# Output projection by seven block products, with weight sums formed during gate and up

## The diff under test

The output projection becomes a seven-product block product too, of 8 matmuls each, on sums of the transposed og block; both products of a group share the tiles for the sums of activations. The order of the 14 products in a group is new, ScalarE copies three more partial values in a group, and VectorE forms four more sums and adds three more partials. x for the residual has two tiles instead of four. Ten weight sums are needed instead of five. VectorE makes them in steps 33 to 47 of gate and up; four of them (s2, s5, p2, p5) pass through the tile `stage` to DRAM and are read back at the seam. The down weights and the output weights load earlier.

In the first stage the layer norm takes the first tiles in other sets, the v products of unit 0 alternate with the transposes, x tiles 4 and 5 wait for the first weights, the weights of head 1 load one unit later, tiles 8 to 11 are normalised over two chunks, and in the last unit the state update moves ahead. The scratch area for software DMA is halved and SBUF offsets move by its size.

```diff
-    if u == 2:
-        return [12, 13, 14, 15]
...
-FIRST = ((0, 1, 0), (1, 1, 1), (2, 2, 2), (4, 2, 4), (6, 2, 6), (8, 4, 8))
+FIRST = ((0, 2, 0), (2, 2, 2), (4, 2, 4), (6, 2, 6), (8, 2, 8), (10, 2, 10), (12, 4, 12))
...
-        return [[], [], [], [8, 9, 10, 11]][c]
+        return [[], [], [8, 9], [10, 11]][c]
...
-        return [tiles[0:1], tiles[1:3], tiles[3:4], []][c]
+        return [[12, 13], [14, 15], [], []][c]
...
+STAGED = ((33, "s2", 0), (34, "s2", 3072), (37, "s5", 0), (38, "s5", 3072), (43, "p2", 0), (44, "p5", 0))
...
-    nc = bass.Bass("TRN2", target_bir_lowering=False)
+    nc = bass.Bass("TRN2", target_bir_lowering=False, dynamic_dma_scratch_size=8192)
...
+    hb = [sb("hb0", 24 * 256, BF16, 195), sb("hb1", 24 * 256, BF16, 88)]
+    ogT = [sb("ogT0", 16 * 256, BF16, 44), sb("ogT1", 16 * 256, BF16, 100)]
...
+    m_ca, m_adc, m_e = sb("mca", 12 * 128, BF16, 123), sb("madc", 12 * 128, BF16, 126), sb("me", 12 * 128, BF16, 151)
+    xo = [sb("xo0", D, F32, 108), sb("xo1", D, F32, 112)]
...
+    capW = {1: sb("capW1", 512, F32, 116), 2: sb("capW2", 512, F32, 118), 3: sb("capW3", 512, F32, 86)}
+    fs11 = sb("fs11", 512, F32, 62)
...
-    cX, cY, cZ, cW = bank[0], bank[1], bank[2], bank[4:8]
+    cX, cY, cZ = bank[0], bank[1], bank[2]
+    oX, oY, oZ = bank[4], bank[5], bank[6]
...
+            sy.wait_ge(sWv[0], 16)
...
+                for n, (at, name, c0) in enumerate(STAGED):
+                    if at == i:
+                        w = 3072 if name[0] == "s" else 4096
+                        sy.wait_ge(sSg, n + 1)
+                        sy.dma_start(out=sum_d[name][:, c0:c0 + w], in_=stage[:, 0:w]).then_inc(sSgD, 16)
...
+                    sy.wait_ge(sSgD, 16 * len(STAGED))
+                    sy.wait_ge(sV[3], NS)
+                    sy.dma_start(out=s2[:, :], in_=sum_d["s2"][:, :]).then_inc(sBk["s2"], 16)
                     sy.wait_ge(sV[6], NS)
                     load_ogT(0)
+                    sy.dma_start(out=s5[:, :], in_=sum_d["s5"][:, :]).then_inc(sBk["s5"], 16)
+                    sy.dma_start(out=p2[:, :], in_=sum_d["p2"][:, :]).then_inc(sBk["p2"], 16)
...
-                    load_xo(0)
-                    load_xo(1)
+            load_xo(0)
+            load_xo(1)
             load_ogT(1)
-            load_xo(2)
-            load_xo(3)
...
+            sy.dma_start(out=p5[:, :], in_=sum_d["p5"][:, :]).then_inc(sBk["p5"], 16)
...
+                for t in range(2):
+
+                    ca, cb = ((21, 11), (12, 22))[t]
+                    if t == 1 and g + 2 < NGRP:
+                        sy.wait_ge(sD[6], g + 1)
+                        sy.dma_start(out=hb[g % 2][:, :], in_=h_d[g + 2, :, :]).then_inc(sHb[g % 2], 16)
+                    sy.wait_ge(sOu[ca], g + 1)
+                    sy.wait_ge(sOu[cb], g + 1)
+                    i = 2 * g + t
+                    sy.dma_start(out=out_d[i * 128:(i + 1) * 128, :], in_=xo[t][:, :]).then_inc(sOuD[t], 16)
...
+                    sy.wait_ge(sW[6], g + 1)
+                    load_ogT(g + 2)
+                if g + 1 < NGRP:
+                    for t in range(2):
+                        sy.wait_ge(sOuD[t], 16 * (g + 1))
+                        load_xo(2 * g + 2 + t)
...
-                for h, at in ((1, 2), (2, 12), (3, 16)):
+                for h, at in ((1, 3), (2, 12), (3, 16)):
...
-                        g.wait_ge(sP, 12 * at + 6)
+                        g.wait_ge(sP, 12 * at + 1)
...
-                    if u == at + 1:
-                        g.wait_ge(sP, 12 * at + 12)
...
+                        g.wait_ge(sP, 12 * u + 4)
                         load_v(h)
-                        g.wait_ge(sP, 12 * at + 18)
+                        g.wait_ge(sP, 12 * u + 7)
...
-                if 13 <= q < 19:
-                    n, r = ((("22", r22), ("11", r11), ("21", r21))[(q - 13) // 2])
-                    half = slice(3072 * ((q - 13) % 2), 3072 * ((q - 13) % 2) + 3072)
+                if q in (6, 13, 14, 15, 16, 17):
+                    n, r, h = {6: ("21", r21, 0), 13: ("21", r21, 1), 14: ("22", r22, 0), 15: ("22", r22, 1),
+                               16: ("11", r11, 0), 17: ("11", r11, 1)}[q]
+                    half = slice(3072 * h, 3072 * h + 3072)
...
-                if 15 <= q < 23:
+                if 13 <= q < 21:
...
-                        g.tensor_scalar(out=wo[k][:, :], in0=wof[b][:, :], scalar1=gnt[:, k % 4:k % 4 + 1], scalar2=1.0,
-                                        op0=ALU.mult, op1=ALU.mult).then_inc(sWoS, 1)
+                        for n in range(2):
+                            o = ((o11, o12), (o21, o22))[k // 8][n]
+                            ins = g.tensor_scalar(out=o[:, (k % 8) * 512:(k % 8) * 512 + 512], in0=wof[b][:, n * 512:(n + 1) * 512],
+                                                  scalar1=gnt[:, k % 4:k % 4 + 1], scalar2=1.0, op0=ALU.mult, op1=ALU.mult)
+                        ins.then_inc(sWoS, 1)
...
-            for i in range(4):
+            for i in (0, 2):
                 tile_transposes(i)
-            for c in range(4):
-                proj(0, "v", c)
+                tile_transposes(i + 1)
+                proj(0, "v", i)
+                proj(0, "v", i + 1)
...
+                    if u == NU:
+                        update(u - 1, c)
...
-                    if u >= 1:
+                    if 1 <= u < NU:
...
+            def outproj(g, m, ps, first):
+                w = {1: p1, 2: p2, 3: o11, 4: o22, 5: p5, 6: o12, 7: o21}[m]
+                y = ogT[g % 2]
+                for k in range(8):
+                    t0 = k * 256
+                    lhs = {1: m_adc[:, k * 128:(k + 1) * 128], 3: m_e[:, k * 128:(k + 1) * 128], 4: m_ca[:, k * 128:(k + 1) * 128],
+                           2: y[:, t0:t0 + 128], 6: y[:, t0 + 128:t0 + 256],
+                           5: y[:, 2048 + t0:2048 + t0 + 128], 7: y[:, 2048 + t0 + 128:2048 + t0 + 256]}[m]
+                    ins = te.matmul(ps[:, :], lhs, w[:, k * 512:(k + 1) * 512], start=(first and k == 0), stop=(k == 7), skip_group_check=True)
+                ins.then_inc(sW[m], 1)
...
-                down(g, 2, cZ, True, True)
+                down(g, 2, cZ, True)
+                te.wait_ge(sCC[2], g + 1)
+                down(g, 7, cX, False)
+                te.wait_ge(sHo, 4 * g + 1)
                 if g == 0:
                     te.wait_ge(sWoS, 16)
-                    te.wait_ge(sMul[11], NS - 1)
-                te.wait_ge(sOT[g % 2], 16 * (g // 2 + 1))
-                outproj(g, 0)
-                if g == 0:
...
                     te.wait_ge(sMul[11], NS)
                     te.wait_ge(sAU22, NS)
-                outproj(g, 1)
+                else:
+                    te.wait_ge(sTm[11], g)
+                outproj(g, 4, oX, True)
+                if g == 0:
+                    te.wait_ge(sBk["s5"], 16)
                 te.wait_ge(sCC[3], g + 1)
-                down(g, 5, cX, False, True)
+                down(g, 5, cX, False)
+                te.wait_ge(sHo, 4 * g + 4)
+                if g >= 1:
+                    te.wait_ge(sAW22, g)
+                outproj(g, 3, oY, True)
                 if g == 0:
-                    te.wait_ge(sDs, 5)
+                    te.wait_ge(sDs, 6)
+                te.wait_ge(sCW[1], g + 1)
+                outproj(g, 1, oX, False)
+                if g == 0:
+                    te.wait_ge(sBk["p2"], 16)
+                else:
+                    te.wait_ge(sAW21, g)
+                outproj(g, 2, oZ, True)
+                te.wait_ge(sCW[2], g + 1)
+                outproj(g, 7, oX, False)
                 te.wait_ge(sAC[12], g + 1)
-                down(g, 6, cY, False, True)
-                outproj(g, 2)
-                outproj(g, 3)
+                down(g, 6, cY, False)
+                if g == 0:
+                    te.wait_ge(sBk["p5"], 16)
+                te.wait_ge(sCW[3], g + 1)
+                outproj(g, 5, oX, False)
+                te.wait_ge(sAW, g + 1)
+                outproj(g, 6, oY, False)
...
+                        state(u - 1, c)
...
-                    if u >= 1:
+                    if 1 <= u < NU:
...
+            def cap_out(g, m):
+                sc.wait_ge(sW[{1: 4, 2: 1, 3: 7}[m]], g + 1)
+                if g >= 1:
+                    sc.wait_ge(sOu[{1: 21, 2: 22, 3: 12}[m]], g)
+                sc.copy(out=capW[m][:, :], in_=oX[:, :]).then_inc(sCW[m], 1)
...
+                if g == 0:
+                    sc.wait_ge(sV[6], NS)
...
+                cap_out(g, 1)
...
+                cap_out(g, 2)
+                cap_out(g, 3)
...
+                    if u == 1 and c == 3:
+                        first_tiles(6)
...
+            def staged_sum(n, name, c0):
+                w = 3072 if name[0] == "s" else 4096
+                x, y = {"s2": (r12, r22), "s5": (r11, r21), "p2": (o12, o22), "p5": (o11, o21)}[name]
+                if n == 0:
+                    v.wait_ge(sWd["12"], 16)
```

(151 more changed lines are left out.)

81 lines of the change are left out of this document (18 added, 63 removed).

## The computation

```python
x = L0_attn_x                                   # (16, 2048, 1024) f32
xn = layernorm(x)
# retention layer: 4 heads, q and k 256 wide, v 512 wide, per head decay gamma
q, k = apply_rotary(xn @ Wq, xn @ Wk); v = xn @ Wv
o = rmsnorm(chunk_retention(q * 256**-0.5, k, v, gamma), gn_weight)
o = o.reshape(B, N, 2048) * silu(xn @ Wg)
s = o @ Wo                                      # 2048 -> 1024
# feed-forward: int32 weights scaled by 1/127, hidden 3072
h = silu(xn @ w_gate.T / 127) * (xn @ w_up.T / 127)
f = h @ w_down.T / 127                          # 3072 -> 1024
return x + s * silu(f)
```

## The kernel as it stood

| | |
|---|---|
| time, median of 3 runs | 1983.13 us (1977.05 to 2229.63) |
| time of the profiled execution | 1975.31 us |
| its span, slowest core | 1973.7 us |
| spans of the 8 cores | 1959.2 to 1973.7 us |
| TensorE busy | 1914.3 us, 97% of the span |
| VectorE busy | 953.3 us, 48% |
| ScalarE busy | 834.2 us, 42% |
| GpSimd busy | 151.6 us, 8% |
| TensorE's share of the chain that ended last | 92% |
| moved by DMA | 204.41 MB |

### Its profile

The page is one execution under the profiler, slowest core; times in us unless marked ns, Lnnn a source line. Parts: engine busy times, 40 slices in busy tenths (PEclk is TensorE's granted clock), DMA queues, the critical chain, the costliest instruction groups (busy, mean ns, idle before and its releaser), DMA issues.

```text
span 1973.7 us, 29158 instructions; the slowest of 8 cores (1959.2 to 1973.7 us)
## 1 busy us (share of the span) xinstructions
PE 1914.3 (97%) x9056; PEld 873.7 (44%) x9056; DVE 953.3 (48%) x1710; ACT 834.2 (42%) x1514; POOL 151.6 (8%) x212
## 2 busy tenths in 40 slices
PE   5969999999999999989999999999999999999999
PEld 2434444444444444434444444444444444444444
DVE  4534443333333334467766666666683333242423
ACT  4646666555555555554444444444421111111111
POOL 0001111111111111010000000121000000000000
PEclk9989999999999999999999999999999999999999
DMA  9485421423211112124534446764457364645451
GB/s 221 108 167 105 97 54 44 78 52 67 57 33 33 29 26 54 33 70 86 118 86 86 86 96 130 165 155 128 108 153 202 114 188 111 181 129 160 140 148 43
DMA packets 220757, 204.41 MB, mean 104 GB/s; under 512 B 131520, under 2 KB 198208, under 8 KB 214336
## 3 DMA queue, kind: packets, MB, share of 16 engines
q1 hardware_dynamic: 211504, 150.11, 27.8%
q0 software_dynamic: 9104, 52.43, 14.3%
HBM read 156.37 MB, written 58.72 MB: 109 GB/s over the span
## 4 chain that ended last, share of the span: by engine, by line
PE 92%; DMA 2%; DVE 2%; issue 1%; ACT 1%; DVEq 1%; SPq 0%; POOL 0%; ACTq 0%; POOLq 0%
PE bank L542 27%; PE bank L484 22%; PE bank L686 15%; PE bank L694 11%; PE bank L480 11%; PE bank L512 3%; PE bank L525 2%; PE bank L507 1%; DMA xnT<-xn 1%; PE bank L495 1%; DMA wr<-gu 0%; DMA hb<-h_d 0%; SPq L317 0%; DVE capG L1096 0%; POOL og L414 0%
## 5 line engine op out<-in xcount | busy, mean ns | idle before, releaser
L484 PE MATMUL bank<-wv,xnT 128*128 128x512 bf16 x1024 | 238.3, 382 | 0.0
L484 PE MATMUL bank<-wg,xnT 128*128 128x512 bf16 x1024 | 235.6, 379 | 0.0
L694 PE MATMUL bank<-wo,ogT 128*128 128x512 bf16 x1024 | 228.8, 379 | 0.0
L993 DVE TENSOR_TENSOR atm<-bank,dp 128x128 bf16<-128x128 f32 x128 | 37.3, 292 | 373.2 <-PE bank L495 373.0
L542 PE MATMUL bank<-xnT,wr 128*128 128x512 bf16 x768 | 181.4, 379 | 7.8 <-ACT capG L815 7.5
L832 ACT ACTIVATE sgf<-capG 128x512 bf16<-128x512 f32 x144 | 90.8, 631 | 222.8 <-DVE capG L1096 222.7
L542 PE MATMUL bank<-xnT,ws 128*128 128x512 bf16 x768 | 181.4, 379 | 0.0
L899 ACT COPY capC<-bank 128x512 f32<-128x512 f32 x48 | 28.1, 586 | 321.7 <-PE bank L686 321.7
L1199 DVE TENSOR_TENSOR capC<-bank,capC 128x512 f32<-128x512 f32 x48 | 33.1, 691 | 256.6 <-PE bank L686 166.5
L694 PEld LDWEIGHTS bank<-wo,ogT 128*128 128x128 bf16 x1024 | 100.2, 98 | 120.8
L484 PEld LDWEIGHTS bank<-wg,xnT 128*128 128x128 bf16 x1024 | 98.7, 98 | 112.6
(11 more groups left out here) (102 smaller groups left out, 2522.3 us busy)
## 6 DMA issues: line engine op xcount, KB each, us to landing
wr<-gu POOLq DMA_DIRECT2D x24, 1024.0 KB, 8.6
h_d<-hst SPq DMA_DIRECT2D x96, 256.0 KB, 7.9
hb<-h_d SPq DMA_DIRECT2D x16, 1536.0 KB, 7.0
xt<-x SPq DMA_DIRECT2D x32, 512.0 KB, 5.7
og_d<-og SPq DMA_DIRECT2D x32, 512.0 KB, 3.3
xo<-x SPq DMA_DIRECT2D x32, 512.0 KB, 4.2
out<-xo SPq DMA_DIRECT2D x32, 512.0 KB, 3.3
wof<-wo POOLq DMA_DIRECT2D x16, 512.0 KB, 9.5
```

The lines of the kernel that those rows point to most:

```text
L484: ins = te.matmul(ps[:, :], xnT[s][:, k * T + t0 + c * 128:k * T + t0 + (c + 1) * 128], w[:, k * 512:(k + 1) * 512], start=(k == 0), stop= ...
L694: ins = te.matmul(cW[w][:, :], ogT[g % 2][:, k * 256 + t * 128:k * 256 + (t + 1) * 128], wo[k][:, n * 512:(n + 1) * 512], start=(k == 0), ...
```

## A guess before measuring

TensorE was taken to bound the kernel; 27.6 + 9 - 1 (late evictions) - 3 (seam) - 0.7 (tail) gave about 32 us off a usual 1977 to 1983, so 1947 us, range 1933 to 1965.

## Timing with the edit

The kernel now needs 2.7% more time.

| | before | after |
|---|---|---|
| time, median | 1983.13 us | 2035.53 us |
| lowest to highest | 1977.05 to 2229.63 us | 2033.34 to 2280.34 us |
| span, slowest core | 1973.7 us | 2031.8 us |
| TensorE busy | 1914.3 us | 1890.3 us |
| VectorE busy | 953.3 us | 1043.1 us |

The change made the kernel slower: 1.0266 times the kernel before, 95% interval 1.024 to 1.0291. (Two of the five executions of each kernel, the highest values, were disturbed and stand in no ratio; without them the medians are 1982.45 and 2033.38 us, 51 us apart.) TensorE has 24 us less to do and the kernel ends some 50 us later, so the question is where it stands still.

The account below looks back on a forecast made before the run.

Parts of the forecast that it names:

- The third stage: Output projection cut from 64 to 56 matmuls a group; over 16 groups 128 fall away, 27.6 us, all reaching the end.
- VectorE's weight sums in gate and up: Gate and up: about 22 us more VectorE work, one piece of at most 2.3 us a step; 1 us late evictions allowed.
- The start: First stage: earlier normalisation of tiles 8 to 11 and head 1's weights out of the transfers' way recover about 9 us.
- The seam: Before the third stage: VectorE relieved, about 5 MB more back from DRAM within the first group; 3 us more loss allowed.
- The rival named: Third stage: block products chained through one copy engine and one VectorE stall each group 2.5 us, 40 us in all.
- the two gains: 27.6 us from fewer matmuls in the third stage and about 9 us recovered at the start.

## Looking back

### Why the prediction was wrong

The prediction said 1947 us and the kernel took 2035.53 us. **The main cause is a wait between two in-order queues in gate and up, and the number that shows it is 53 us: with the store of each staged weight sum issued ahead of the step's stores of hidden values, and nothing else changed, the kernel took 1982.15 us instead of 2035.53 (51 us going by the ratios to the kernel before, 1.001 and 1.0266).** VectorE stood 14.8, 14.6 and 12.0 us for the tile `stage`, whose store sat in the sync queue behind stores that waited for a product VectorE had yet to make.

Point by point:

- *The third stage: 128 matmuls fall away, 27.6 us, all of it reaches the end.* The mechanism and its size held. A group went from 31.94 to 30.21 us, 16 times 1.73 = 27.7 us, with no gap of TensorE from group to group. The stage as a whole gained 16.0 us, since its first group and the tail gave the rest back: 7.8 us were the wait for the last staged sum, 0.8 us the longer tail (5.8 us behind the start of the last matmul, 5.0 before), and about 3 us the lower clock after that wait, where two products took 3.4 and 2.8 us instead of 1.7 each.
- *VectorE's weight sums in gate and up: "each step has only one piece of at most 2.3 us beside ten evictions of about 0.7 us, in a step of 12.1 us", so 1 us is allowed.* This is the step that failed, and it failed twice; the stage lost 68.2 us. The length of the pieces was right (1.76 and 2.29 us). The list of what stands beside them was short: every second step VectorE also forms five sums of 0.69 us for gate and up's own weights, and it was busy 69.27 us of 100 before the change. And a budget of busy time per step says nothing on who waits behind each piece. First, the staged pieces share one tile, so each needs the transfer of the last one finished, and the issue of that transfer was never followed through the sync queue: about 49 us of the 68.2 (47.6 of 65.1 in the mean of the eight cores). Second, the place of the pieces ahead of the add for block 21 has 0.3 us of slack in an odd step, not the step's average, and each piece there cost up to nearly its whole length: from the add hangs ScalarE's SiLU, from the SiLU's place in ScalarE's queue a copy, from the copy TensorE. With the twelve pieces moved behind the product of block 21 (and the other repairs in place) the kernel went from 0.9931 to 0.9863 of the time before (1968.31 to 1950.1 us; 13.4 us going by the ratios), and the stage from 614.0 to 591.9 us, from 608.8 to 591.7 in the mean of the eight cores.
- *The start: earlier normalisation and "head 1's weights out of the way" recover about 9 us.* Half right, and the 9 us had no working behind them. With head 1's weights loaded at their old times, the other changes to the first stage brought the first gate matmul from 866.9 to 858.6 us, and from 861.9 to 856.3 in the mean of the eight cores. But moving the weights did not take them out of the way: all four, 3 MB in bf16 from 6 MB in float32, were issued within 13 us beside two transposes of x, one of which held the sync queue for 28.2 us, and the transpose of k that TensorE needed stood behind it. The start came out 5.9 us longer; with the old load times the kernel took 2017.76 us instead of 2035.53. They do not meet on every core. In the kernel with only the staged store put first, which loads them at the new times too, four cores had no hold over 11.4 us and reached their first gate matmul at 847.3 to 856.0 us, some 11 us earlier in the mean than the kernel before; the other four reached it at 870.1 to 874.6 us. So the gain forecast is there where the transfers miss each other, but the slowest core sets the kernel's time. I had looked at what the loads left behind, and not at what stands where they went.
- *The seam: 3 us for about 5 MB from DRAM.* Under-sized: 7.8 us for the last sum alone, which was issued behind the loads of x and og. With only the staged store put first the wait was 5.4 us; with the read-back issued ahead of those loads as well, and head 1's weights at their old times, it was 2.0 us.
- *The rival named, a stall of 2.5 us in every group of the third stage, to 1985 us,* did not happen: TensorE is busy for all of the 340 us from 1560 to 1900 us in the repaired kernels. The slower outcome that did come was in a part of the kernel that the prediction had priced at 1 us.

With the faults taken out (the staged store first, head 1's weights at their old times, the last sum read back first, the pieces behind the product) the kernel took 1950.1 us, 1.4% under the kernel before. That is 27 us under the kernel before by the ratio, 0.9863, where the prediction had 32 us: the two gains were about there to be had. What was missing was the price of where the change's parts stand in three queues.

The Trainium skill, page "TensorE: Matmul & The Clock Gate", section "Architectural detail: the array is 16× 32×32, not 1× 128×128", states that ScalarE's and VectorE's queues are strict first in, first out. The trace agrees: the copy whose operand was ready at 1299.77 us ran behind the SiLU, at 1315.61 us, while ScalarE stood idle for 17.98 us.

That head 1's loads and the transposes slowed each other is shown by the move of the loads. How they do it is not, nor why they do on some cores only: the profile has the queue held for 28.2 us at a DMA share near 1.0 and 106 GB/s, and no more. The Trainium skill, page "DMA: Bandwidth & Descriptors", section "Issuing engines are not separate DMA queues", says that transfers started by the scalar, sync and GpSimd engines run on the same 16 DMA engines and interleave. The trace fits that: a load issued by GpSimd took 34.9 us to land instead of 13.9, and a transpose issued by the sync engine held its queue for 28.2 us instead of 1.24.

### What to carry to other kernels

For work that is to fill an idle engine, don't ask whether it fits the average step, but what stands behind it in its own queue and what the first thing behind it releases; then walk each new transfer through its issuing queue to the last thing ahead of it, above all if that waits for the engine that will wait for the transfer. A one-tile staging buffer is fine, but its store has to be issued when its data is ready, ahead of anything that waits longer. And when loads are moved to a new time, list what else the DMA queues carry at that time.

### What the runs showed of the hardware

- A DMA transpose issued by the sync engine can hold its queue far longer than its usual 1.24 us: 28.23 us here, while two weight loads of 2 MB of source each were in flight, just behind two of 1 MB. It was the same on seven of the eight cores, 19.0 to 28.3 us, and 6.0 us on the eighth, whose wait for k was 2.0 us. In a second kernel with the loads at the same times it was 24.7 to 28.5 us on four cores and 4.2 to 11.4 us on four; with the loads spread over 35 us it was at most 5.0 us on all eight.
- The granted clock fell in the long waits of TensorE and cost something past them: 8 matmuls that take 1.89 us take 3.57 us after the 7.8 us wait in the third stage, and the granted clock was 0.50 in the 12 us slice in which the 14.83 us wait in gate and up ended. The cores' mean granted clock went from 0.994 to 0.998 down to 0.977 to 0.983, and was 0.994 to 0.998 again with the waits gone.
- A staged piece of 3072 or 4096 columns (0.75 or 1 MB) took 3.3 to 12.5 us to land in gate and up, with the store issued at once. The longest is over a whole step of 12.1 us, so one tile for pieces a step apart is near its limit, though no piece waited for it there.
